# One attention tile per four scan steps instead of two, with the order of TensorE's work in those steps changed

## The edit

The tile number is now m // 4. The scores of a tile are taken in steps m with m % 4 == 0, their maximum in the next step, the exponential, its sum's reciprocal, the normalisation and the transposes in m % 4 == 2, the copy of the transposed tile in m % 4 == 3. In steps with m % 4 == 0 TensorE broadcasts the next B ahead of the y sums, and takes the scores between the two halves of the y sums.

```diff
 # VectorE
-                t = (m - 2) // 2
-                if m % 2 == 0 and 0 <= t < NT:
+                t = m // 4
+                if m % 4 == 2:
                     v.wait_ge(s["att_exp"], t + 1)
                     v.reciprocal(...)
...
-                t = (m - 1) // 2
-                if m % 2 == 1 and t < NT:
+                t = m // 4
+                if m % 4 == 1:
                     v.wait_ge(s["energy"], t + 1)
                     v.tensor_reduce(...)
 # ScalarE
-                t = (m - 2) // 2
-                attending = m % 2 == 0 and 0 <= t < NT
-                if attending:
+                t = m // 4
+                if m % 4 == 2:
                     act.wait_ge(s["att_max"], t + 1)
                     act.activation(... ACT.Exp ...)
...
-                if attending:
+                if m % 4 == 2:
                     act.wait_ge(s["att_rec"], t + 1)
                     act.activation(... ACT.Copy, scale=arec ...)
+                if m % 4 == 3:
                     act.wait_ge(s["attT_ps"], t + 1)
                     act.copy(attT ...)
 # TensorE
+            def y_sums(m, h):
+
+                return pe.matmul(bank(4 + h), ident[:], lb[6 + m % 2][:, 512 * h:512 * h + 512], start=m % DS == 0, stop=m % DS == DS - 1)
+
+            def next_b(m):
+                if m + 3 < STEPS:
+                    pe.wait_ge(s["b_copied"], m + 3)
+                    if m % 4 == 1:
+                        pe.wait_ge(s["att_exp"], m // 4 + 1)
+                    if m % 4 == 3:
+                        pe.wait_ge(s["attT"], m // 4 + 1)
+                    spread(6, 0, m + 3, s["bmat"])
+
             for m in range(STEPS):
-                n, t = m % DS, m // 2
+                t = m // 4
                 pe.wait_ge(s["hc"], m + 1)
                 if m + 1 < STEPS:
                     spread(7, DS, m + 1, s["cmat"])
+                if m % 4 == 0:
+                    next_b(m)
                 if m == DS:
                     pe.wait_ge(s["y_taken"], NH)
                 pe.wait_ge(s["hc_tail"], m + 1)
-                for h in range(NH):
-                    ins = pe.matmul(bank(4 + h), ident[:], lb[6 + m % 2][:, 512 * h:512 * h + 512], start=n == 0, stop=n == DS - 1)
-                ins.then_inc(s["ysum"], 1)
-
-                if m + 3 < STEPS:
-                    pe.wait_ge(s["b_copied"], m + 3)
-                    if m % 2 == 1:
-                        pe.wait_ge(s["att_exp"], min(NT, t + 1))
-                    elif m >= 2:
-                        pe.wait_ge(s["attT"], min(NT, t))
-                    spread(6, 0, m + 3, s["bmat"])
-                if t < NT:
+                y_sums(m, 0)
+                if m % 4 == 0:
                     pe.wait_ge(s["b_copied"], m + 4)
-                if t < NT and m % 2 == 0:
                     pe.matmul(ps[:, 6, 0:L], ...).then_inc(s["energy"], 1)
-                elif t < NT:
+                y_sums(m, 1).then_inc(s["ysum"], 1)
+                if m % 4 != 0:
+                    next_b(m)
+                if m % 4 == 2:
+                    pe.wait_ge(s["b_copied"], min(m + 4, STEPS))
                     pe.wait_ge(s["att_norm"], t + 1)
                     for k in range(LT):
                         ins = pe.transpose(...)
```

## The program it belongs to

```python
# first layer, for each of 16 state numbers n (B 4 sequences of 256, DI = 256 channels)
state = state * exp(delta * A[:, n]) + (delta * u) * B_t[n]
y_t   = sum over n of state * C_t[n]
# third layer: needs the context only, so it can be computed early
query = ctx @ Wq.T + bq
key   = ctx @ Wk.T + bk
attention = softmax(query @ key.T)          # 4 x 256 x 256
x = x + layernorm(x) @ attention            # over the positions
```

## The kernel as it stood

| | us |
|---|---|
| three runs, median | 520.47 |
| lowest, highest | 518.55, 521.56 |
| profiled execution, its own time | 520.61 |
| profiled execution, span | 518.8 |
| busy: TensorE, VectorE, ScalarE, GpSimd | 352.8, 385.4, 271.1, 258.0 |
| VectorE's 32 scans (L556), busy | 73.0 |
| their first and last start | 55.7, 169.7 |

### Its profile

How to read it: one execution, slowest core, us unless ns; L and a number is a source line. 1 busy time by engine, 2 the same in 40 slices (tenths; PEclk the granted TensorE clock), 3 DMA queues, 4 the chain that set the end, 5 groups by cost and what they waited for, 6 DMA issues and landing times.

```text
span 518.8 us, 8255 instructions
## 1 busy us (share of the span) xinstructions
PE 352.8 (68%) x1731; PEld 245.2 (47%) x1734; DVE 385.4 (74%) x1022; ACT 271.1 (52%) x641; POOL 258.0 (50%) x237
## 2 busy tenths in 40 slices
PE   5666576775877534548841299999999999998000
PEld 3223122322322212326741178888888998986000
DVE  3789698999999887989769756656564777667932
ACT  3859676675666139863227446555556555544000
POOL 6240788886899205530000477666631405465774
PEclk9878599999999855887755579999999999999555
DMA  8999999000000010000191169888875868788344
GB/s 239 298 326 312 384 388 340 0 2 0 0 1 0 2 40 0 1 1 0 54 313 39 51 189 288 266 252 270 250 244 169 246 219 256 223 283 271 89 125 121
DMA packets 62880, 84.98 MB, mean 164 GB/s; under 512 B 7578, under 2 KB 42098, under 8 KB 62834
## 3 DMA queue, kind: packets, MB, share of 16 engines
q1 hardware_dynamic: 56370, 65.57, 38.1%
q0 software_dynamic: 6464, 18.91, 13.2%
HBM read 48.67 MB, written 35.78 MB: 163 GB/s over the span
## 4 chain that ended last, share of the span: by engine, by line
PE 48%; DVE 20%; ACT 13%; issue 8%; DMA 5%; POOLq 2%; POOL 2%; SPq 1%; ACTq 0%; DVEq 0%
PE ps L1353 15%; PE ps L1371 10%; PE ps L1176 6%; ACT ps L937 3%; PE ps L1362 3%; PE ps L1334 3%; DVE big L556 2%; DMA wgate<-in_L_ffn_w_gate_dram 2%; POOLq L431 2%; DMA g<-in_L_ffn_w_dram 2%; ACT area L1041 2%; DVE big L477 2%; DVE big L568 2%; ACT w L945 2%; PE ps L1157 2%
## 5 line engine op out<-in xcount | busy, mean ns | idle before, releaser
L425 POOL DMA_INDIRECT area<-y_dram,g x64 | 61.3, 957 | 69.9 <-DVE g L789 40.1
L438 POOL DMA_INDIRECT w<-y_dram,g x64 | 60.5, 945 | 69.5 <-PE ps L1353 42.5
L393 POOL TENSOR_TENSOR big<-w,big 128x1024 f32<-128x1024 f32 x32 | 75.2, 2351 | 27.6 <-DVE big L522 21.5
L556 DVE TENSOR_TENSOR_SCAN big<-ps,big 128x1024 f32<-128x1024 f32 x32 | 73.0, 2280 | 3.1 <-ACT ps L937 2.8
L1176 PE MATMUL ps<-big,ident 128*128 128x512 f32 x128 | 63.5, 620 | 2.6 <-POOL big L380 1.5
L1371 PE MATMUL ps<-g,area 96*128 96x256 f32 x202 | 61.7, 387 | 0.7 <-DMA g<-in_L_ffn_w_dram 0.7
L1353 PE MATMUL ps<-w,big 128*128 x256 | 53.5, 333 | 0.0
L1353 PE MATMUL ps<-w,area 128*128 128x192 f32 x252 | 52.0, 328 | 0.4 <-ACT area L1062 0.3
L839 DVE SCALAR_TENSOR_TENSOR area<-ps,big,area 128x96 f32<-128x96 f32 x64 | 20.3, 318 | 40.4 <-ACT area L1068 38.2
L1068 ACT ACTIVATE area<-ps 128x96 f32<-128x96 f32 x127 | 31.7, 250 | 29.7 <-PE ps L1353 28.8
L1353 PEld LDWEIGHTS ps<-w,area 128*128 128x128 f32 x252 | 43.9, 189 | 5.6 <-ACT area L1062 2.5
(11 more groups left out here) (258 smaller groups left out, 750.7 us busy)
## 6 DMA issues: line engine op xcount, KB each, us to landing
y_dram<-w SPq DMA_DIRECT2D x2, 8192.0 KB, 34.6
y_dram<-area SPq DMA_DIRECT2D x64, 256.0 KB, 3.5
w<-in_L_ffn_w_dram SPq DMA_DIRECT2D x16, 768.0 KB, 9.6
g<-in_L_ffn_w_dram SPq DMA_DIRECT2D x101, 96.0 KB
ctxT<-in_L_ffn_w_dram SPq DMA_DIRECT2D x26, 96.0 KB
area<-in_L_ffn_w_dram SPq DMA_DIRECT2D x2, 1024.0 KB, 10.6
xt<-in_x_dram SPq DMA_DIRECT2D x1, 1024.0 KB, 5.8
y_dram<-area SPq DMA_DIRECT2D x1, 1024.0 KB, 5.5
```

The lines of the kernel that those rows point to most:

```text
L393: pool.tensor_tensor(pair(lb[2 + m % 2]), bsb[m % 2].unsqueeze(1).broadcast_to([P, NH, 512]), du[:, :, 512 * c:512 * c + 512], ALU.mult).t ...
L425: pool.indirect_dma_start(g_buf[j % GATHERS], None, rows, bass.IndirectOffsetOnAxis(ap=idx[:, j:j + 1], axis=0)).then_inc(gathered[j % GAT ...
L438: pool.indirect_dma_start(picks[q], None, y_dram, bass.IndirectOffsetOnAxis(ap=slot[:, n:n + 1], axis=0)).then_inc(picked[t], 16)
L556: v.tensor_tensor_scan(lb[4 + m % 2], bank(2 * (m % 2), 2), lb[2 + m % 2], 0.0, ALU.mult, ALU.add).then_inc(s["scan"], 1)
```

## Expected

VectorE was taken to bound all 32 scan steps once four steps hide a tile's chain. The scan went from 110.2 us to 8 x 13.4, 107.2 us, a gain of 3.0 us: 517.2 us predicted, range 514.3 to 520.3.

## Timing with the edit

The edit saved 1.3% of the run time.

The changed kernel takes 511.71 us in the median of six runs (509.92 to 514.94), the kernel before 520.36 us in the same comparison (514.5 to 521.56). The ratio is 0.9868 with a 95% interval of 0.9834 to 0.9902; applied to 520.36 us, that is 6.9 us less, between 5.1 and 8.6; the two medians lie 8.65 us apart. The profiled execution has a span of 510.3 us against 518.8 us.

The account below looks back on a forecast made before the run.

Parts of the forecast that it names:

- the size of a group: Scan, four steps with one tile: 13.2 us from scans, reduction and reciprocal, plus 0.2 us added wait, 13.4 us.
- the same sum: Whole scan: before, 8 x 7.42 plus 16 x 3.18 is 110.2 us; after, 8 x 13.4 is 107.2; gain 3.0.
- Attention steps wait for a chain, plain steps for VectorE.: Scan before the change: 3.71 us a step with a tile, chained through TensorE, VectorE, ScalarE; 3.18 us without, on VectorE.
- The same eight tiles over 32 steps leave VectorE as the bound of all of them.: All 32 scan steps: no work removed, one tile per four steps; if the chain hides, VectorE bounds each group, 13.2 us.
- The spacing hides the chain, and the order only shortens it.: Attention tile in the scan: four steps should hide its chain; B before the y sums and earlier scores shorten it.
- Reduction and reciprocal cost 0.5 us a group.: VectorE, each group: reduction 0.42 us, partly overlapping the next scan, and a one-column reciprocal, about 0.1 us by estimate.
- ScalarE's slack is used up, so 0.2 us are added per group.: ScalarE after a reduction: exponential takes 1.02 us, C's copy ends 1.02 us before its product; 0.2 us added a group.
- The start of the scan and the change of halves may take a little.: Scan start and switch of token halves: may take a little of the 3.0 us gain; no size given.
- The gain in the scan reaches the end.: After the scan: a chain starting with the last y, so the gain, 3.0 us, is expected at the kernel's end.
- The rival that the prediction named: Each group: ScalarE and GpSimd fall behind, VectorE waits 1 us or more; 14.4 us a group, kernel 525 us; slower 0.09.

## Afterwards

### Why the prediction was wrong

Forecast were 517.2 us and a gain of 3 us; measured were 511.7 us, and a gain of 6.9 us by the ratio (5.1 to 8.6). The main cause of the gain is that VectorE, which the whole scan hangs on, no longer waits for the scores (the product of query and key of one attention tile) ahead of the reduction that takes their row maximum. That idle time fell from 6.7 to 0.5 us over the eight tiles, and the stretch from the first scan to the last fell from 114.0 to 108.1 us, by 5.9 us. With the spacing of four steps and TensorE's old order, in which the broadcast of B and the scores come behind the y sums (the sums of the products over n), but that wait taken out, the stretch fell from 114.7 to 110.4 us, which shows the wait to be most of it.

The step that failed is the size of a group, the four steps that now carry one tile: 13.4 us were forecast, and a group in which nothing else waits, a steady one, took 13.08 us. With 13.08 us in its place the same sum gives a gain of 5.6 us. The reason given for the gain, the spacing of the tiles, failed as well.

The steps of the prediction, one by one:

- *Attention steps wait for a chain, plain steps for VectorE.* Borne out: 3.71 us a step with a tile, 3.19 us without. What VectorE waited for in the chain were the scores, 0.61 us a tile.
- *The same eight tiles over 32 steps leave VectorE as the bound of all of them.* Borne out in the four steady groups: they take 13.08 or 13.09 us, of which four plain steps are 12.75 us. The first two groups wait for other engines, and one holds the change of token halves.
- *The spacing hides the chain, and the order only shortens it.* This was the wrong reason. With the spacing alone the kernel took 519.8 us, ratio 1.0007 (0.9974 to 1.0040), and a tile still added 1.04 us, since in seven of the eight tiles the scores came 0.6 us or more after VectorE had got to the reduction, although the tiles were twice as far apart. With the new order alone, at one tile per two steps, it took 517.3 us, ratio 0.9969 (0.9926 to 1.0012): the wait before the reduction fell to 0.23 us, and VectorE waited 0.64 us for ScalarE's copy of the broadcast C instead. ScalarE copied the previous tile's transposed halves first, and this copy came 0.7 us later in the step than before the change, because half of TensorE's y sums now stood behind the scores and pushed back the next broadcast of B. The two parts pay only together: the order, above all the place of B's broadcast, brings the scores in time, and the spacing puts the transposes and their copy into steps in which no scores are taken.
- *Reduction and reciprocal cost 0.5 us a group.* They cost 0.33 us. The reciprocal costs nothing: in the changed kernel the scans on either side of it start at 91.43 and 94.62, 3.19 us apart, as in a step without one.
- *ScalarE's slack is used up, so 0.2 us are added per group.* This is the term that missed most. Nothing is added. The exponential was taken to delay C's copy by 1.02 us, all the room that a plain step has. In the changed kernel the copy ends 2.06 us after the start of the scan (at 93.49), against 1.29 us in a plain step before the change, so the delay is 0.77 us; the product that needs the copy starts at 93.74 without a wait, with 0.25 us to spare. Together with the term above this makes 13.4 us out of 13.08; over eight groups that is 2.6 us, nearly the whole distance between the forecast 3.0 us and the 5.9 us that the scan gave.
- *The start of the scan and the change of halves may take a little.* The start gave 1.8 us: from the first scan to the first reduction it was 8.7 us and is 6.9 us, since the first tile's scores came 2.26 us after VectorE had got to the reduction before the change and 0.50 us after it now. The next two groups gave 1.3 us of it back: they took 14.10 and 14.66 us instead of 13.08, with waits of 1.04 us for C's copy, 1.28 us for GpSimd's product with B and 0.23 us before another product; before the change one pair there took 8.72 us instead of 7.42. Where the second half of the tokens begins, the scans on either side start 6.66 us apart where it was 6.41 us, which took 0.25 us; a wait of 0.55 us for C's copy in a later step of the kernel before is gone. That all this nearly cancels, so that 5.9 us lies so near the 5.6 us of the corrected sum, is luck.
- *The gain in the scan reaches the end.* It does: 5.9 us lies inside the interval of 5.1 to 8.6 us. The profiled spans differ by more, 8.5 us, and that rest is no work of the change that any run shows. From the last scan's start to the end of the span it took 349.1 us before and 346.8 us in the changed kernel; 348.6, 347.8, 344.0 and 345.5 us in the four kernels of the experiments, whose work there is the same. Two kernels with the same group time, the changed one and the one with the scores after both halves of the y sums, differ by 2.8 us there; from 83 to 96 us after the start of the last scan, TensorE's mean granted clock was 0.61 in the first and 0.88 in the second, which is the shorter one. In the kernel before it was 0.53 in that stretch, and what sets it apart from the changed kernel by 2.3 us stays open.

So of the 5.5 us between the forecast 517.2 and the measured median of 511.7 us, the size of the group explains 2.6 us. The sum itself, 3.0 us off 520.47, gives 517.5 us; no term gives the other 0.3. The rest is not settled: the stretch behind the scan differs by 2.3 us in the two profiled executions, and the executions of the changed kernel alone spread over 5.0 us.

The rival that the prediction named, ScalarE and GpSimd falling behind by 1 us a group, appeared in a milder form in two experiments: 0.64 us a tile with the new order at one tile per two steps, and 0.16 us with the old order and the reduction's wait taken out. The changed kernel has it in its first two groups, with 1.04 and 1.28 us, and in none of the four steady ones.

The Trainium skill says in "Perfetto Trace Analysis", in the section "Tensor Engine Instruction (MATMUL, LD_WEIGHTS)", that ScalarE, VectorE and GpSimd are strict FIFO, first in, first out. The traces agree. The timeline of the kernel before, around one reduction:

```profile
91.35 2.35 POOL L393 TENSOR_TENSOR big<-w,big 128x1024 f32<-128x1024 f32 x1
...
92.12 1.30 ACT L937 ACTIVATE ps<-big,small 128x510 f32<-128x510 f32 x2
...
93.81 0.96 DVE L568 TENSOR_TENSOR big<-ps,big 128x768 f32<-128x768 f32 x1
...
95.38 0.42 DVE L572 TENSOR_REDUCE small<-ps 128x1 f32<-128x256 f32 x1 [0.61 <-PE ps L1189]
...
95.72 2.28 DVE L556 TENSOR_TENSOR_SCAN big<-ps,big 128x1024 f32<-128x1024 f32 x1
```

The scan that followed the reduction had its decay (L937) ready at 93.42 us and its B product (L393) at 93.70 us, VectorE ended its product (L568) at 94.77 us, and yet the scan started at 95.72 us, behind the reduction, which waited for the scores until 95.38 us.

### What to carry to other kernels

A wait that an in-order engine meets once per piece of side work can cost the same however far apart the pieces are: here a tile added 1.04 us at one per two steps and at one per four. Spreading the pieces out paid only once what they wait for also came earlier, so look for the row whose bracket names a late producer, and move that producer's first dependency ahead of bulk work. A reordering can fail alone because it uncovers the next queue; here, by the ratios, the order alone took 1.6 us off and the spacing alone put 0.4 us on, each with an interval that includes no change, and together they took 6.9 us off. When a forecast adds a guess for "slack about used up", lay out the rows of the new schedule first: C's copy still had 0.25 us.

### What was not expected of the hardware

A reciprocal of one column behind a 2.28 us scan is free here. The trace of the changed kernel gives it 0.14 us, but it begins at 93.63, before the scan that ends at 93.71, and the next scan starts 3.19 us after the one before it, as in a plain step. The Trainium skill says in "VectorE: DVE Perf Modes", in the section "The DRAIN you can't avoid", that the pipeline is flushed after every VectorE instruction, and that a next one which is not held starts earlier. The overlap of 0.08 us agrees with the second.

The scan starts with TensorE at half its clock. The view by stretches of the changed kernel (length, busy time of TensorE, its weight loads, VectorE, ScalarE and GpSimd with instructions, then the granted clock, DMA share and GB/s):

```profile
58.00:61.00 3.00, 2.29 (x4) 1.12 (x5) 2.97 (x3) 2.13 (x4) 3.00 (x3) 0.50 1.05 390
61.00:64.00 3.00, 3.00 (x6) 1.36 (x5) 2.50 (x3) 1.20 (x4) 3.00 (x3) 0.50 1.02 373
64.00:67.00 3.00, 3.00 (x9) 1.43 (x8) 3.00 (x4) 1.02 (x3) 0.94 (x2) 0.84 1.04 391
```

The clock stands at 0.50, the lower level of 1.2 GHz, through the first two stretches; it rises in the third, after TensorE was busy for the whole of the second. Of the eight tiles only the first one's scores come late, by 0.5 us, and its reduction starts at 62.34, within the slow stretch. With the old order and the old spacing the first reduction waited 2.26 us, with the old order and the new spacing 2.75 us, against 0.6 to 0.7 us in the other tiles that waited; with the new order at the old spacing it waited 0.50 us too. So the start of the scan is where the old order cost most. That the slow clock is the reason fits these rows, but no run varies the clock alone.
